# A transformer block on eight cores: the second member's cross norm and queries moved ahead of the first cross scores, signals per tile of columns, one wait ahead of each doubling

## Chip, cores and metric

One Trainium2 chip, 8 cores in two dies of four. Each core computes two of the 16 batch rows ("members") and shares nothing with the others. The metric is the device time of the slowest core in microseconds (us).

## The reference

x is (16, 112, 320), the context (16, 375, 192), all float32. Heads: 20 of width 16. The feed-forward part goes to 2 x 1280 columns and back.

```python
h1 = _ln(x, n1_g, n1_b)
x = _attn(h1, h1, q1, k1, v1, o1_w, o1_b, heads) + x        # self attention over 112 tokens
h2 = _ln(x, n2_g, n2_b)
x = _attn(h2, context, q2, k2, v2, o2_w, o2_b, heads) + x   # cross attention over 375 tokens
h3 = _ln(x, n3_g, n3_b)
a, g = jnp.split(h3 @ ff_w1 + ff_b1, 2, axis=-1)
return a * jax.nn.gelu(g, approximate=False) @ ff_w2 + ff_b2 + x
```

`_attn` is softmax attention with scale 1/4; `_ln` is a layer norm with gain and bias.

## The kernel before

**Engines.** Every engine's work is written out by hand as one straight list of steps, and semaphores tie the lists together. TensorE (PE) has the matmuls and transposes. VectorE (DVE) has norm statistics, maxima over keys, splits, divisions, residuals and gates. ScalarE (ACT) has exponentials, GELU and many copies out of PSUM. GpSimd (POOL) has the power -1/2 of each norm's variance; SyncE (SP) issues the loads in order, and two of them wait for a count of `doubled` (lines 255 and 258).

**PSUM as a table of uses.** `USES` (lines 54 to 85) names each use of a PSUM bank or pair of banks, its place (b0 to b7, or the pairs Sa, Sb, Fa, Fb), and the earlier uses that must have been emptied before it. `claim` on PE waits for these, `fill` signals that it can be read, `empty` that it has been read. The order of the table is the order on PE.

**Norms.** `norm_stats` (line 815) and `norm_scale` (line 822) on VectorE, with `norm_rstd` (line 1046) on GpSimd in between, make the normalised rows `z`. `norm_turn` (line 274) transposes them on PE in three pieces, and `norm_columns` (line 674 on ScalarE, line 831 on VectorE) applies gain and bias while it copies them into `hT`, in three tiles `kt`. Only for the first norm does each of the first two tiles signal `columns_ready`; the other norms' readers wait for the last tile. For the first norm the steps are `norm_turn(0, 0)`, `keep_busy(2)`, `norm_turn(0, 1)`, `keep_busy(1)` on PE (lines 529 to 532); `keep_busy` issues matmuls on a tile of ones that nobody reads. On VectorE the buffer of maxima `mx` is cleared (line 964) just ahead of `norm_columns(0, 1)`.

**Maxima.** The scores are computed transposed, so the maximum over keys has to be known before: for each of ten cross units k (five groups of four heads for each of the two members) PE makes the scores in the plain orientation (`cross_max`, line 379, four matmuls of 375 columns, one for each row group r), and VectorE reduces each (`take_cross_maxima`, line 871). When two units are reduced, `double_maxima` (line 883) copies them beside themselves, after it has waited for the release of each of the eight reductions, its own engine's; `cross_turn` (line 359) transposes the result on PE, `round_negmax` on ScalarE and `split_negmax` on VectorE make the negated maxima `negmax` from it.

**Scores and values.** `cross_scores(k, ahead)` (line 407) puts the shift by `negmax` (line 395) and the transposed scores (line 402) into the banks of Sa and then Sb, and the maxima matmuls of unit `ahead` between them. `exps` on ScalarE (line 731) makes exponentials of either half, and `cross_values` (line 437) multiplies them by the values into use `pc{k}`. In PE's list (lines 592 to 669) member 1's norm is turned after the first scores, and its queries are projected (`project_queries`, line 479) after `cross_values(0)` and a bare `cross_maxima(4)`, ahead of the second turn:

```python
                cross_turn(0)
                cross_maxima(2)
                cross_scores(0)
                norm_turn(1, 1)
                cross_scores(1, 3)
                cross_values(0)
                cross_maxima(4)
                project_queries(1)
                cross_turn(1)
                cross_values(1)
```

ScalarE makes member 1's columns between the exponentials of units 0 and 1, and copies its queries (`take_cross_queries`, line 703) in the turn of unit 1 (lines 789 to 804). `norm_turn(1, 1)` also turns the row `b1`.

**Feed-forward.** `feed_up` (line 490) multiplies columns of `hT` by the first weights, tiles 0 and 1 first (line 500, for j = 0 and 1), tile 2 after these (line 508); `feed_down` (line 514) multiplies by the second weights (line 521). Ahead of `feed_up("f00")` PE waits for member 0's third norm to be emptied, ahead of `feed_up("fd3")` for member 1's (lines 639 and 656).

## Time and profile before

| what | us |
|---|---|
| median of 3 runs | 132.12 (131.95 to 132.19) |
| the profiled execution, its own time | 132.07 |
| span of its slowest core | 130.3 (cores: 129.5 to 130.3) |
| PE busy | 123.7 (95% of the span) |
| PE weight loads, beside it | 89.7 |
| VectorE busy | 61.0 |
| ScalarE busy | 41.9 |
| GpSimd busy | 8.2 |

The span runs from the first to the last instruction of a core; the 1.8 us between it and the time lie around it. PE's busy time is that of pipelined matmuls, whose ends are modelled: a matmul's row reaches beyond the start of the next one. The granted clock of PE is 1.000 as a mean on every core (0.999 on core 7). All times below count from the start of the span.

### The profile page before, as it was taken

Reading aid. Unit: us, or ns where it says so; the run is one execution under the profiler, and the core shown is the slowest. Engines: PE = TensorE matmul, PEld = TensorE weight load, DVE = VectorE, ACT = ScalarE, POOL = GpSimd, SP = SyncE. Lnnn points to the kernel's source line nnn. Section 1 sums busy time; section 2 is a strip of 40 time slices with the busy share of each in tenths; the row PEclk is TensorE's granted clock in tenths of the full one; section 3 lists DMA queues with packets and bytes.
Section 4 is the critical chain, followed back from the end, with each engine's and each line's share of the span. In section 5 each row is a group of like instructions: output and inputs, shape, how many; then the busy total and the mean of one; then the engine's idle time right before and its main releaser. Section 6 shows DMA issues by size and latency. Waiting matters only on the chain.

```text
span 130.3 us, 3187 instructions; the slowest of 8 cores (129.5 to 130.3 us)
## 1 busy us (share of the span) xinstructions
PE 123.7 (95%) x1346; PEld 89.7 (69%) x1346; DVE 61.0 (47%) x166; ACT 41.9 (32%) x97; POOL 8.2 (6%) x19
## 2 busy tenths in 40 slices
PE   5989999999999999999999999998999999999990
PEld 2366764767576855586788888778886788778860
DVE  5680257214636448787178876360536302230111
ACT  4030621264253140292455665271511020210110
POOL 0480000000001000100000000040002200000000
PEclk9999999999999999999999999999999999999999
DMA  4899980000499992397000000000000000001001
GB/s 106 182 268 233 240 213 1 0 0 5 97 345 233 269 230 46 66 249 229 12 0 5 0 5 0 5 0 5 0 0 0 5 0 3 0 0 44 5 0 44
DMA packets 5552, 10.24 MB, mean 79 GB/s; under 512 B 1116, under 2 KB 4514, under 8 KB 5154
## 3 DMA queue, kind: packets, MB, share of 16 engines
q1 hardware_dynamic: 5266, 9.88, 30.2%
q8 instruction: 11, 0.18, 0.6%
q10 hardware_dynamic: 272, 0.15, 0.4%
q14 instruction: 3, 0.02, 0.1%
HBM read 9.74 MB, written 0.29 MB: 77 GB/s over the span
## 4 chain that ended last, share of the span: by engine, by line
PE 52%; issue 35%; DVE 7%; DMA 2%; POOL 2%; DVEq 0%; POOLq 0%
PE ps L312 10%; PE ps L500 9%; PE ps L521 8%; PE ps L303 5%; PE ps L320 4%; PE ps L508 3%; DMA x<-in_x 2%; PE ps L374 2%; PE ps L280 2%; DVE mx L862 2%; PE ps L433 2%; PE ps L486 2%; PE ps L337 2%; DVE mx L874 1%; PE ps L383 1%
## 5 line engine op out<-in xcount | busy, mean ns | idle before, releaser
L736 ACT ACTIVATE probs<-ps 125x672 f32<-125x672 f32 (+2 forms) x28 | 18.9, 701 | 18.3 <-PE ps L402 10.4
L874 DVE TENSOR_REDUCE mx<-ps 112x1 f32<-112x375 f32 x40 | 19.6, 542 | 3.9 <-PE ps L383 3.8
L500 PEld LDWEIGHTS ps<-hT,w_s 128*128 128x128 f32 x128 | 17.6, 192 | 2.3 <-issue 1.1
L500 PE MATMUL ps<-hT,w_s 128*128 128x112 f32 (+1 forms) x128 | 18.7, 297 | 0.4 <-issue 0.4
L383 PE MATMUL ps<-k2T,q2T 32*112 32x375 f32 x80 | 15.3, 505 | 0.2 <-ACT q2T L710 0.2
L932 DVE SCALAR_TENSOR_TENSOR uT<-ps,b_s,gl 128x112 f32<-128x112 f32 (+1 forms) x16 | 5.0, 357 | 19.2 <-ACT gl L752 19.2
L752 ACT ACTIVATE gl<-ps,b_s 128x112 f32<-128x112 f32 (+1 forms) x16 | 5.2, 373 | 27.0 <-PE ps L508 27.0
L402 PE MATMUL ps<-q2T,k2T 32*125 32x112 f32 x240 | 13.7, 273 | 0.0
L402 PEld LDWEIGHTS ps<-q2T,k2T 32*125 32x125 f32 x240 | 13.0, 183 | 0.0
L521 PE MATMUL ps<-w_s,uT 128*112 128x320 f32 x40 | 12.2, 444 | 0.0
L1048 POOL TENSOR_TENSOR rstd<-var_eps,neghalf 112x1 f32<-112x1 f32 x6 | 3.5, 576 | 91.8 <-DVE var_eps L820 91.8
L521 PEld LDWEIGHTS ps<-w_s,uT 128*112 128x112 f32 x40 | 6.6, 176 | 3.3 <-issue 0.3
L320 PE MATMUL ps<-ctxT,wkv_s 128*128 128x375 f32 (+1 forms) x24 | 8.6, 488 | 0.0
L312 PE MATMUL ps<-wkv_s,ctxT 128*125 128x320 f32 (+1 forms) x24 | 7.8, 445 | 0.0
L447 PE MATMUL ps<-probs,v_s 125*17 125x112 f32 x240 | 7.7, 261 | 0.0
L383 PEld LDWEIGHTS ps<-k2T,q2T 32*112 32x112 f32 x80 | 5.8, 170 | 2.5 <-issue 1.4
L272 PE MATMUL ps<-warm 128*128 128x512 bf16 x13 | 5.8, 603 | 1.5 <-DVE warm L954 1.5
L303 PE MATMUL ps<-hT,wkq_s 128*128 128x224 f32 (+3 forms) x36 | 6.8, 369 | 0.4 <-DVE hT L836 0.4
L395 PE MATMUL ps<-negmax,row_of 32*125 32x336 bf16 x40 | 6.7, 336 | 0.0
L303 PEld LDWEIGHTS ps<-hT,wkq_s 128*128 128x128 f32 (+3 forms) x36 | 4.9, 171 | 2.3 <-issue 2.3
L508 PE MATMUL ps<-hT,w_s 64*128 64x112 f32 (+1 forms) x64 | 6.3, 314 | 0.0
L447 PEld LDWEIGHTS ps<-probs,v_s 125*17 125x17 f32 x240 | 5.2, 97 | 1.4 <-issue 0.8
(92 smaller groups left out, 145.6 us busy)
## 6 DMA issues: line engine op xcount, KB each, us to landing
w_s<-in_w SPq DMA_DIRECT2D x1, 2560.0 KB, 13.3
w_s<-in_w SPq DMA_DIRECT2D x1, 1600.0 KB, 8.4
w_s<-in_w SPq DMA_DIRECT2D x2, 640.0 KB, 16.6
wkq_s<-in_wkq SPq DMA_DIRECT2D x2, 320.0 KB, 6.1
wvo_s<-in_wvo SPq DMA_DIRECT2D x1, 640.0 KB
wqo_s<-in_wqo SPq DMA_DIRECT2D x2, 320.0 KB
ctxT<-in_ctx_t SPq DMA_DIRECT2D x2, 187.5 KB, 6.2
wkv_s<-in_wkv SPq DMA_DIRECT2D x1, 320.0 KB, 8.1
```

Of the source, the lines that this page charges most:

```text
L303: mm = pe.matmul(ps[p:p + m, psum.bank(use), 0:T], wkq_s[0:r, kt, c:c + m], hT[0:r, kt], start=kt == 0, stop=kt == KT - 1)
L312: mm = pe.matmul(ps[0:count, psum.bank(use), 0:D], xT[0:r, kt], w[0:r, kt, w0:w0 + D], start=kt == 0, stop=kt == len(rows) - 1)
L320: mm = pe.matmul(ps[:, psum.bank(use), 0:J], wkv_s[0:r, kt, 128 * m:128 * m + 128], ctxT[0:r, b, kt], start=kt == 0, stop=kt == 1)
L383: mm = pe.matmul(ps[0:N, psum.bank(use), 0:J], q2T[rows_of(r), b, g], k2T[rows_of(r), b, g // 2], start=True, stop=True)
L395: pe.matmul(ps[0:JW, r, 0:JT * N], row_of[rows_of(r), k % 2:k % 2 + 1].broadcast_to([RG, JW]), negmax[rows_of(r), TURNS.index(f"tm1{k // 2 ...
L402: mm = pe.matmul(ps[0:JW, r, jt * N:jt * N + N], k2T[rows_of(r), b, g // 2, jt * JW:jt * JW + JW], q2T[rows_of(r), b, g], start=False, sto ...
L447: mm = pe.matmul(ps[RG * r:RG * r + VW, psum.bank(use), 0:N], v2s[:, b, jt, c], probs[0:JW, slot, r, jt * N:jt * N + N], start=jt == 0, st ...
L500: pe.matmul(ps[:, psum.bank(use) + half, j * w:j * w + w], w1_s[:, kt, half * F + 128 * (2 * i + j):half * F + 128 * (2 * i + j) + 128], h ...
L508: mm = pe.matmul(ps[:, psum.bank(use) + half, j * w:j * w + w], w1_s[p, 2, half * F + 128 * (2 * i + j):half * F + 128 * (2 * i + j) + 128 ...
L521: mm = pe.matmul(ps[0:N, psum.bank(use), 0:D], uT[:, b, i, j * N:j * N + N], w2_s[:, 2 * i + j], start=first and j == 0, stop=last and j == 1)
L736: psum.empty(act.activation(probs[0:keys, slot_of(name), 2 * half:2 * half + 2, 0:width], ps[0:keys, 2 * half:2 * half + 2, 0:width], ACT. ...
L874: psum.empty(dve.tensor_reduce(mx[:, maxima_of(f"tm1{k // 2}"), r, k % 2:k % 2 + 1], ps[0:N, psum.bank(use), 0:J], AX.X, ALU.max), use)
```

## The change

Five things are edited.

- **Signals per tile.** `norm_columns` signals `columns_ready` after tiles 0 and 1 for every norm, not for the first alone. A helper `wait_columns(n, b, kt)` waits for one tile; `project_queries` waits tile by tile in its first pass, and `feed_up` takes `fresh`, the member whose third norm is new, and waits tile by tile for it ("f00" for member 0, "fd3" for member 1).
- **Order of member 1's cross norm and queries.** On VectorE `norm_stats(1, 1)` goes ahead of the maxima of unit 1, and `norm_scale(1, 1)` between its two halves; `take_maxima_of(2)` goes ahead of `split_negmax("tm10")`. On PE `norm_turn(1, 1)` goes ahead of `cross_turn(0)`, `project_queries(1)` ahead of the first `cross_scores`, and the maxima of units 3 and 4 go beside the scores of units 0 and 1. On ScalarE the columns, the copy of b1 and the query copies go ahead of the first exponentials.
- **One wait.** `double_maxima` waits for the last of its reductions only; VectorE makes them in order.
- **Start.** `keep_busy(2)` becomes `keep_busy(1)`, and the clearing of `mx` goes behind `norm_columns(0, 1)`.
- **Table.** `USES` is put in the new order, and from n11 on to f00 many of the uses in b4 to b7 get another bank.

```diff
--- before.py
+++ after.py
@@ -63,25 +63,25 @@
     ("n10", "b5", "o00"), ("ta01", "b7", "w10"), ("tb01", "b4", "pd1"), ("w11", "b6", "pe1"), ("q0", "b5", "n10"),
     ("c11", "b7", "ta01"), ("tc01", "b6", "w11"), ("x0r2", "b2", "se1b"), ("x0r3", "b3", "se1b"), ("x0r0", "b0", "se1a"),
     ("x0r1", "b1", "se1a"), ("o01", "b4", "tb01"), ("x1r2", "b5", "q0"), ("x1r3", "b6", "tc01"), ("x1r0", "b7", "c11"),
-    ("x1r1", "b0", "x0r0"), ("w12", "b1", "x0r1"), ("c12", "b2", "x0r2"), ("tm10", "b3", "x0r3"), ("x2r2", "b5", "x1r2"),
-    ("x2r3", "b6", "x1r3"), ("x2r0", "b7", "x1r0"), ("x2r1", "b4", "o01"), ("s0a", "Sa", "x1r1 w12"), ("s0b", "Sb", "c12 tm10"),
-    ("n11", "b5", "x2r2"), ("x3r2", "b6", "x2r3"), ("x3r3", "b7", "x2r0"), ("s1a", "Sa", "s0a"), ("s1b", "Sb", "s0b"),
-    ("x3r0", "b4", "x2r1"), ("x3r1", "b6", "x3r2"), ("pc0", "b7", "x3r3"), ("x4r2", "b4", "x3r0"), ("x4r3", "b5", "n11"),
-    ("x4r0", "b6", "x3r1"), ("x4r1", "b7", "pc0"), ("q1", "b4", "x4r2"), ("tm11", "b5", "x4r3"), ("pc1", "b6", "x4r0"),
-    ("x5r2", "b7", "x4r1"), ("x5r3", "b5", "tm11"), ("s2a", "Sa", "s1a"), ("s2b", "Sb", "s1b"), ("x5r0", "b4", "q1"),
...
-    ("tb11", "b2", "s9b"), ("tc11", "b0", "ta11"), ("f02", "Fb", "f00"), ("o11", "b1", "pc9"), ("acc0", "b3", "s9b"),
-    ("n21", "b2", "tb11"), ("fd3", "Fa", "f01"), ("fd4", "Fb", "f02"), ("f10", "Fa", "fd3"), ("acc1", "b0", "tc11"),
-    ("f11", "Fb", "fd4"), ("f12", "Fa", "f10"),
...
+    ("x1r1", "b0", "x0r0"), ("w12", "b1", "x0r1"), ("c12", "b2", "x0r2"), ("n11", "b1", "w12"), ("tm10", "b3", "x0r3"),
+    ("x2r2", "b5", "x1r2"), ("x2r3", "b6", "x1r3"), ("x2r0", "b7", "x1r0"), ("x2r1", "b0", "x1r1"), ("q1", "b4", "o01"),
+    ("x3r2", "b5", "x2r2"), ("x3r3", "b6", "x2r3"), ("s0a", "Sa", "x2r1 n11"), ("s0b", "Sb", "c12 tm10"),
+    ("x3r0", "b7", "x2r0"), ("x3r1", "b4", "q1"), ("x4r2", "b5", "x3r2"), ("x4r3", "b6", "x3r3"), ("s1a", "Sa", "s0a"),
+    ("s1b", "Sb", "s0b"), ("x4r0", "b7", "x3r0"), ("x4r1", "b4", "x3r1"), ("pc0", "b5", "x4r2"), ("tm11", "b6", "x4r3"),
+    ("pc1", "b7", "x4r0"), ("x5r2", "b4", "x4r1"), ("x5r3", "b5", "pc0"), ("s2a", "Sa", "s1a"), ("s2b", "Sb", "s1b"),
+    ("x5r0", "b6", "tm11"), ("x5r1", "b7", "pc1"), ("x6r2", "b4", "x5r2"), ("x6r3", "b5", "x5r3"), ("s3a", "Sa", "s2a"),
+    ("s3b", "Sb", "s2b"), ("x6r0", "b6", "x5r0"), ("x6r1", "b7", "x5r1"), ("tm12", "b4", "x6r2"), ("pc2", "b5", "x6r3"),
...
+    ("f01", "Fa", "pc8 n20"), ("tb11", "b2", "s9b"), ("tc11", "b0", "ta11"), ("f02", "Fb", "f00"), ("o11", "b1", "pc9"),
+    ("acc0", "b3", "s9b"), ("n21", "b2", "tb11"), ("fd3", "Fa", "f01"), ("fd4", "Fb", "f02"), ("f10", "Fa", "fd3"),
+    ("acc1", "b0", "tc11"), ("f11", "Fb", "fd4"), ("f12", "Fa", "f10"),
...
@@ -286,6 +286,13 @@
                 def member(b):
                     return hT[:, :, b * N:b * N + N]
 
+                def wait_columns(n, b, kt):
+
+                    if kt < KT - 1:
+                        pe.wait_ge(columns_ready[b], (KT - 1) * n + kt + 1)
+                    else:
+                        psum.wait_emptied(pe, f"n{n}{b}")
+
                 def project_keys_queries(blocks):
 
                     for i in blocks:
@@ -293,10 +300,7 @@
                     for kt, r in enumerate(BIASED):
                         pe.wait_ge(wkq_loaded[kt], 16)
                         for b in MEMBERS:
-                            if kt < KT - 1:
-                                pe.wait_ge(columns_ready[b], kt + 1)
-                            else:
-                                psum.wait_emptied(pe, f"n0{b}")
+                            wait_columns(0, b, kt)
                         for i in blocks:
                             use = f"kq{i}"
                             for p, c, m in KQ_BLOCKS[i]:
@@ -479,15 +483,17 @@
                 def project_queries(b):
 
                     use = f"q{b}"
-                    psum.wait_emptied(pe, f"n1{b}")
                     psum.claim(pe, use)
                     for m in range(KT):
                         for kt, r in enumerate(BIASED):
+                            if m == 0:
+                                wait_columns(1, b, kt)
                             mm = pe.matmul(ps[:, psum.bank(use), m * N:m * N + N], wqo_s[0:r, kt, 128 * m:128 * m + 128],
                                            member(b)[0:r, kt], start=kt == 0, stop=kt == KT - 1)
                     psum.fill(mm, use)
 
-                def feed_up(use, parts=(0, 1)):
+                def feed_up(use, parts=(0, 1), fresh=None):
+
 
                     i, members = next((i, members) for name, i, members in FEEDS if name == use)
                     if 0 in parts:
@@ -496,11 +502,15 @@
                     w = len(members) * N
                     for j in parts:
                         for kt in range(2):
+                            if j == 0 and fresh is not None:
+                                wait_columns(2, fresh, kt)
                             for half in range(2):
                                 pe.matmul(ps[:, psum.bank(use) + half, j * w:j * w + w],
                                           w1_s[:, kt, half * F + 128 * (2 * i + j):half * F + 128 * (2 * i + j) + 128], hT[:, kt, c],
                                           start=kt == 0 and j == 0, stop=False)
                     if 1 in parts:
+                        if fresh is not None:
+                            wait_columns(2, fresh, KT - 1)
                         for j in range(2):
                             for half in range(2):
 
@@ -527,7 +537,7 @@
                 keep_busy(10)
                 pe.wait_ge(const_loaded, 32)
                 norm_turn(0, 0)
-                keep_busy(2)
+                keep_busy(1)
                 norm_turn(0, 1)
                 keep_busy(1)
                 pe.wait_ge(zero_row_set, 1)
@@ -594,16 +604,15 @@
                 cross_maxima(1)
                 context_values(1, 2)
                 context_keys(1, 2)
+                norm_turn(1, 1)
+                cross_turn(0)
+                cross_maxima(2)
+                project_queries(1)
+                cross_scores(0, 3)
+                cross_scores(1, 4)
                 for jt in range(JT):
                     psum.wait_emptied(pe, f"w0{jt}")
-                cross_turn(0)
-                cross_maxima(2)
-                cross_scores(0)
-                norm_turn(1, 1)
-                cross_scores(1, 3)
                 cross_values(0)
-                cross_maxima(4)
-                project_queries(1)
                 cross_turn(1)
                 cross_values(1)
                 psum.wait_emptied(pe, "q1")
@@ -636,8 +645,7 @@
                 norm_turn(2, 0)
                 cross_values(8)
                 pe.wait_ge(w1_loaded, 48)
-                psum.wait_emptied(pe, "n20")
-                feed_up("f00")
+                feed_up("f00", fresh=0)
                 psum.wait_emptied(pe, "pc8")
                 heads_turn(1, 1, 0)
                 cross_values(9)
@@ -653,8 +661,7 @@
                 feed_down(0, 0, first=True)
                 norm_turn(2, 1)
                 feed_down(0, 1)
-                psum.wait_emptied(pe, "n21")
-                feed_up("fd3")
+                feed_up("fd3", fresh=1)
                 feed_up("fd4")
                 feed_down(0, 2)
                 feed_down(0, 3)
@@ -678,7 +685,7 @@
                     for kt, r in enumerate(ROWS):
                         ins = act.activation(hT[0:r, kt, b * N:b * N + N], ps[0:r, psum.bank(use), kt * N:kt * N + N],
                                              ACT.Identity, scale=lnc[0:r, n, kt, 0:1], bias=lnc[0:r, n, kt, 1:2])
-                        if n == 0 and kt < KT - 1:
+                        if kt < KT - 1:
                             ins.then_inc(columns_ready[b], 1)
                     psum.empty(ins, use)
 
@@ -785,19 +792,18 @@
                 take_context_keys(1, 1)
                 take_values("w12", v2s[:, 1, 2])
                 take_context_keys(1, 2)
+                psum.wait_filled(act, "n11")
+                norm_columns(1, 1)
+                act.copy(b1_s[:], ps[:, psum.bank("n11"), 3 * N:3 * N + 2 * FT]).then_inc(b1_turned, 1)
                 round_negmax("tm10")
+                take_cross_queries(1)
                 for k in range(len(CROSS)):
                     exps(f"s{k}", 0, JW, JT * N)
                     if k in (3, 5, 7):
                         round_negmax(f"tm1{k // 2 + 1}")
                     exps(f"s{k}", 1, JW, JT * N)
-                    if k == 0:
-                        psum.wait_filled(act, "n11")
-                        act.copy(b1_s[:], ps[:, psum.bank("n11"), 3 * N:3 * N + 2 * FT]).then_inc(b1_turned, 1)
-                        norm_columns(1, 1)
                     if k == 1:
                         take_heads("pc0", 0, [0])
-                        take_cross_queries(1)
                         round_negmax("tm11")
                         take_heads("pc1", 0, [1])
                     if 3 <= k < 9:
@@ -835,7 +841,7 @@
                     for kt, r in enumerate((128, 128, 128) if n == 2 else ROWS):
                         ins = dve.tensor_scalar(hT[0:r, kt, b * N:b * N + N], ps[0:r, psum.bank(use), kt * N:kt * N + N],
                                                 lnc[0:r, n, kt, 0:1], lnc[0:r, n, kt, 1:2], ALU.mult, ALU.add)
-                        if n == 0 and kt < KT - 1:
+                        if kt < KT - 1:
                             ins.then_inc(columns_ready[b], 1)
                     psum.empty(ins, use)
 
@@ -878,12 +884,12 @@
                         take_cross_maxima(k, r)
 
                 def double_cross_maxima(p):
-                    double_maxima(f"tm1{p}", 2, [f"x{k}r{r}" for k in (2 * p, 2 * p + 1) for r in range(4)])
+                    double_maxima(f"tm1{p}", 2, [f"x{k}r{r}" for k in (2 * p, 2 * p + 1) for r in (2, 3, 0, 1)])
 
                 def double_maxima(turn, groups, uses):
 
-                    for use in uses:
-                        psum.wait_emptied(dve, use)
+
+                    psum.wait_emptied(dve, uses[-1])
                     m = mx[:, maxima_of(turn)]
                     dve.tensor_copy(m[:, :, 8:8 + groups], m[:, :, 0:groups])                       .then_inc(doubled, 1)
 
@@ -961,9 +967,9 @@
                     norm_stats(0, b)
                 for b in MEMBERS:
                     norm_scale(0, b)
-                dve.memset(mx[:], 0.0).then_inc(maxima_cleared, 1)
                 dve.wait_ge(const_loaded, 32)
                 norm_columns(0, 1)
+                dve.memset(mx[:], 0.0).then_inc(maxima_cleared, 1)
                 make_masks()
                 take_keys(0)
                 take_keys(2)
@@ -996,12 +1002,15 @@
                 heads_columns(0, 1)
                 take_maxima_of(0)
                 add_residual(0, 1)
-                take_maxima_of(1)
+                norm_stats(1, 1)
+                take_cross_maxima(1, 2)
+                take_cross_maxima(1, 3)
+                norm_scale(1, 1)
+                take_cross_maxima(1, 0)
+                take_cross_maxima(1, 1)
                 double_cross_maxima(0)
-                norm_stats(1, 1)
+                take_maxima_of(2)
                 split_negmax("tm10")
-                norm_scale(1, 1)
-                take_maxima_of(2)
                 take_maxima_of(3)
                 double_cross_maxima(1)
                 take_maxima_of(4)
```

## Rows read from the trace of the kernel before

**Rows 1.** The page: PE busy, and its granted clock in 40 slices.

```profile
PE 123.7 (95%) x1346; PEld 89.7 (69%) x1346; DVE 61.0 (47%) x166; ACT 41.9 (32%) x97; POOL 8.2 (6%) x19
...
PEclk9999999999999999999999999999999999999999
```

**Rows 2.** Timeline of PE, core 0 (start us, us, line, operation).

```profile
6.67 0.94 PE L272 MATMUL ps<-warm 128*128 128x512 bf16 x2
7.45 0.45 PE L280 MATMUL ps<-eye,z 112*128 112x112 f32 x3
```

**Rows 3.** Timeline of PE, core 5, start.

```profile
7.39 0.51 PE L280 MATMUL ps<-eye,z 112*128 112x112 f32 x3
...
8.56 0.43 PE L303 MATMUL ps<-hT,wkq_s 128*128 128x224 f32 x1 [0.44 <-DVE hT L836]
```

**Rows 4.** Timeline of VectorE, core 5, start.

```profile
6.77 0.56 DVE L828 TENSOR_SCALAR z<-x,mv,rstd 112x320 f32<-112x320 f32 x1 [0.45 <-POOL rstd L1048]
```

**Rows 5.** Timeline of VectorE, core 0, the first self doubling.

```profile
21.45 1.16 DVE L869 TENSOR_REDUCE mx<-ps 112x4 f32<-112x448 f32 x2
22.74 0.18 DVE L888 COPY mx<-mx 112x20 f32<-112x20 f32 x1
```

**Rows 6.** Timeline of VectorE, core 0, maxima and norm of member 1.

```profile
50.68 1.91 DVE L874 TENSOR_REDUCE mx<-ps 112x1 f32<-112x375 f32 x4 [0.39 <-PE ps L383]
52.92 0.17 DVE L888 COPY mx<-mx 112x8 f32<-112x8 f32 x1 [0.33 <-DVE mx L874]
53.00 0.49 DVE L816 BATCH_NORM_STATS2 stats<-x 112x6 f32<-112x320 f32 x1
...
54.55 0.45 DVE L828 TENSOR_SCALAR z<-x,mv,rstd 112x320 f32<-112x320 f32 x1
```

**Rows 7.** Chain that ended last, 50.5 to 54.6 us: a wait instruction.

```profile
52.63 0.05 DVEq L140
```

**Rows 8.** Timeline of PE, core 0, 51 to 75 us.

```profile
51.70 1.43 PE L320 MATMUL ps<-ctxT,wkv_s 128*128 128x375 f32 x4
53.35 0.45 PE L356 MATMUL ps<-eye,mx 112*128 112x112 f32 x2 [0.22 <-DVE mx L888]
53.72 0.90 PE L383 MATMUL ps<-k2T,q2T 32*112 32x375 f32 x8
...
59.35 1.32 PE L383 MATMUL ps<-k2T,q2T 32*112 32x375 f32 x8
60.97 2.23 PE L486 MATMUL ps<-hT,wqo_s 128*128 128x112 f32 x18 [0.29 <-DVE mx L874]
...
64.32 1.08 PE L383 MATMUL ps<-k2T,q2T 32*112 32x375 f32 x3 [0.20 <-ACT q2T L710]
64.94 0.35 PE L395 MATMUL ps<-negmax,row_of 32*125 32x336 bf16 x2
...
71.83 0.77 PE L447 MATMUL ps<-probs,v_s 125*17 125x112 f32 x24
72.53 0.57 PE L383 MATMUL ps<-k2T,q2T 32*112 32x375 f32 x2
...
74.17 0.47 PE L356 MATMUL ps<-eye,mx 112*128 112x112 f32 x2
```

**Rows 9.** Timeline of ScalarE, core 0: columns of member 1, exponentials.

```profile
56.99 1.11 ACT L679 ACTIVATE hT<-ps,lnc 128x112 f32<-128x112 f32 x3
...
66.03 1.44 ACT L736 ACTIVATE probs<-ps 125x672 f32<-125x672 f32 x2 [1.47 <-PE ps L402]
```

**Rows 10.** Timeline of PE, core 0, where feed-forward units start.

```profile
88.27 2.01 PE L500 MATMUL ps<-hT,w_s 128*128 128x112 f32 x16 [0.44 <-issue]
...
101.11 1.24 PE L521 MATMUL ps<-w_s,uT 128*112 128x320 f32 x4
102.36 1.97 PE L500 MATMUL ps<-hT,w_s 128*128 128x224 f32 x9
```

**Rows 11.** Timeline of VectorE, columns of member 0, third norm.

```profile
87.17 0.99 DVE L836 TENSOR_SCALAR hT<-ps,lnc 128x112 f32<-128x112 f32 x3 [0.60 <-PE ps L280]
```

18 rows, old and new, of the table USES are left out of this document.

## The prediction

> **What bounds the kernel.** I read the page first: the span is 130.3 us and PE is busy for 123.7 of it, while VectorE has 61.0 and ScalarE 41.9 [rows 1]. So PE's own queue sets the end, and a change is worth only what it takes out of that queue: either matmul time, or stretches in which PE waits. Those stretches are short and spread out, so I then read the timeline, engine by engine, in five places: the start, the doubling of the self maxima, the stretch from 50 to 75 us where the second member's cross queries are made, and the two places where the feed-forward part waits for fresh columns. The reader is to compare starts with starts: a busy PE row ends with a modelled tail, which covers a wait of up to some 0.4 us.
>
> **The start (one warming matmul fewer, the clearing of mx behind the columns).** On core 0 the two warming matmuls between the transposes start at 6.67 and the next transposes at 7.45, 0.78 us for two, the lower of PE's two speeds [rows 2]. On core 5, warm by then, the transposes at 7.39 wait for VectorE, whose scaled rows are done at 6.77 + 0.56 = 7.33, and the first projection starts at 8.56 [rows 3, 4]; core 0 is no later. So the matmul taken out frees core 0 by about 0.25 us (its transposes can begin at 7.10, but run at the lower speed), and core 5 by nothing. The slowest core counts, and core 5 becomes that: I take 0.0, with 0.0 and 0.25 as ends. The clearing (0.48 on VectorE) moves behind the columns of the second member and ahead of the masks, which ScalarE needs only for the projections, over 4 us later: nothing, and 0.5 us if that cover went.
>
> **One wait ahead of a doubling copy.** A cross doubling waits for eight releases of its own earlier reductions. At 52.92 the copy starts 0.33 after the last reduction's end [rows 6]; the chain shows three wait instructions in between, the first at 52.63 [rows 7], and with one wait the copy would stand there. So each of five cross doublings comes 0.29 earlier. The self doublings have four and two waits: the first copy starts 0.13 after the reductions (21.45 + 1.16 to 22.74) [rows 5], so it gains 0.09, the second one about 0.06. PE waits for both self copies (they stand right behind its last context projection), so 0.15 goes to the end. The cross copies are counted in the next part; of the last three none is awaited.
>
> **The stretch from 50 to 72 us.** I use the clock of the trace of before and follow PE through the new order.
> - VectorE: the residual of member 1 is added by 50.29 (VectorE idles 0.39 from there to 50.68), so statistics (0.49), mean and variance (two small steps) run from 50.33 to about 51.2, and two maxima follow to about 52.1. The power on GpSimd is back by then (statistics to scaled rows took 1.55, 53.00 to 54.55), so the rows are scaled from 52.07 to 52.52 instead of from 54.55 [rows 6]. The other two maxima end at 53.43, the copy runs 53.46 to 53.63. Before, it ended at 53.09: the first doubling is *later* by 0.55, for the norm's 1.3 us ahead of it less the 0.29.
> - PE ends context keys at 51.70 + 1.28 = 52.98 and turns the norm at once (0.44, bias row included), then waits for the copy until 53.90 (as before 0.26 behind its end), some 0.45; before it waited 0.37 for the copy, until 53.35 [rows 8]. The four maxima matmuls of unit 2 (0.83) end at 55.11.
> - The columns of member 1 come from ScalarE at 53.72, 1.11 for three [rows 9]; the last is there at 54.96. The query projection starts without a wait and takes 2.0 (2.23 with tail [rows 8]): 57.10.
> - The scores of unit 0 with the maxima of unit 3: the negated maxima of the first pair follow four reductions (1.91, from 55.2, since the matmuls' tails end 0.90 after their start) and the rounding's split (0.4), and are there at 57.49, so 0.3 of wait, absorbed in part by the maxima matmuls beside it. Such a unit takes 1.64 undisturbed (72.53 to 74.17) [rows 8]: end about 59.0.
> - Unit 1 with the maxima of 4, right behind it: its second half needs the exponentials of unit 0, which start 1.10 after the shift (64.94 to 66.03) and take 1.44 for two halves [rows 8, 9]. That costs some 0.7: end 61.1. The query copies of member 1 on ScalarE (57.3 to 58.4) lie just ahead of these exponentials, and hide beside the score matmuls; if they did not, 0.2.
> - Values 0, turn, values 1 (0.70, 0.32, 0.70): 62.8. Here unit 2 starts, which started at 64.32 before. Gone are the eight matmuls at 59.35 as a stage of their own (they took 1.61 until 60.97, against 0.88 from 53.72), the wait for a bank before the projection at 60.97, and the waits for queries and for negated maxima around 64.32 [rows 8]. Unit 2 now meets negated maxima at 63.0 and ends at 64.5, unit 3 at 66.6 (0.6 of wait for exponentials, as before), turn and values 67.8, unit 4 from its shift at 68.24 to 69.8.
> - Before, the same point was 71.83 [rows 8]. So this stretch gives 2.0.
> Bounds: the waits removed between 59.35 and 64.94 alone, without any gain behind them, are 0.7 + 0.5 + 0.5 = 1.7, less 0.1 lost at the turn and 0.3 + 0.3 of new waits: 1.0 as the low end. With neither of the two new waits it is 2.6. I take 2.0, as the walk gives it. From unit 4 on PE and VectorE go round in a loop that the change doesn't touch, so nothing more comes and nothing is given back. Of the queues passed, SP's holds the load of the second feed-forward weights behind the first cross doubling: it starts 0.55 later and lands over 30 us ahead of its use; GpSimd's power is the next thing in its own. The banks change names there, but each is still claimed behind a user that has long left.
>
> **Signals per tile of columns.** With the first feed-forward unit PE idles 0.44 by the row, 0.51 from starts, since a row of values lasts 0.77 but its follower starts after 0.70 [rows 8, 10]. The columns run on VectorE from 87.17 for 0.99 [rows 11], so the first third is there at 87.7, when PE is free (87.76), the second at 88.0, when its third matmul is due. All of 0.50 goes. At 102.36 four matmuls started 101.11 and stand (1.24 - 0.43) / 3 = 0.27 apart, so PE was free at 102.19: 0.17 goes [rows 10]. The signals ride on instructions that exist. The added waits on PE, if each cost a separate wait instruction in the open, would be seven of 0.05, 0.35 in all; they stand ahead of weight loads behind running matmuls, so I take 0.
>
> **Sum.** 0.0 + 0.15 + 2.0 + 0.50 + 0.17 = 2.8. The profiled execution took 132.07 us (130.3 plus 1.8 around it), the median shown is 132.12, so it stands for the runs: 132.07 - 2.85 = **129.2 us**.
>
> **Rivals.**
> - *A new wait takes half of it.* Two score units now follow each other with no values between, and ScalarE has the query copies ahead of the first exponentials. If units 0 and 1 lose 0.5 each beyond the walk, the stretch gives 1.0: 130.2. For it: unit 3 behind unit 2 showed such a wait already. Against: the walk has 1.0 of such waits in it. Chance 0.24.
> - *The start counts too.* If the slowest core is one of those at the lower speed until 7.4 us, 0.25 more: 128.9. The order of cores varies with the arrival of x. Chance 0.10.
> - *The change doesn't do what it says.* The norm ahead of the doubling delays all negated maxima, and the loop of maxima, turn and scores, not the queries, was the bound: the stretch gives 0.2, and only the signals and the self copies are left: 131.1. Against it is the row at 60.97, where PE waits, with the maxima of unit 4 already issued. Chance 0.06.
> - *Slower: the clock.* PE, which gets denser on all eight cores, is granted less of it. 122 us of the end hang on PE; from a mean granted clock of 122 / (122 + 2.8 + 0.3) = 0.975 down the gain is gone, and at 0.95 it is 129.2 + 6.4 = 135.6. Against it: the page shows nine tenths or more of the clock in every slice with PE busy at 95% [rows 1]. Chance 0.03. The Trainium skill, "TensorE: Matmul & The Clock Gate", Part 1, says that a die with three or more cores on dense matmuls is held to 13/16 of the full clock; by that rule the new kernel would take about 157 us (an estimate from that page), and this kernel, with eight busy cores, would have shown it already, which its trace doesn't.
>
> **Numbers.** The forecast has 0.57, the rivals 0.43. A difference of 0.2% (0.26 us) is about what a measurement of this kernel can tell from none. Faster by more: all but the clock and a mishap that just cancels, 0.95; within: 0.02; slower: 0.03. The range takes in the start (0.25 down), the stretch from 1.1 to 2.4, and waits on PE that cost up to 0.3: 128.5 to 130.4, with the third and fourth rival outside.
>
> **What would show it.** Right: the transposes of the second member's cross norm stand ahead of the first cross turn, near 53; PE waits some 0.45 ahead of that turn; unit 2 starts 1.4 us earlier, after taking out 0.15 that all gain ahead of it; the copy follows the reductions by 0.04; no idle time ahead of the first feed-forward unit. Wrong: first projection still waiting for a step that I call covered, PE idle ahead of unit 1's shift by over 1 us, exponentials starting later than 1.2 after a shift, or a clock below 1.00.

## The result, and the profile after

The changed kernel takes **130.33 us** (median of 4 runs, 129.34 to 131.09) against 132.12 (131.95 to 132.19): a ratio of 0.9863, 95% interval 0.9836 to 0.9889. That is faster, and inside the range, but 1.1 us above the forecast of 129.2. The four times form two pairs: 129.34 and 129.63, 131.04 and 131.09. So the first view to read is spans and granted clock by core, of the profiled execution (131.09):

```profile
core 0: 126.7 us, clock 1.000
core 1: 127.3 us, clock 0.997
core 2: 129.1 us, clock 0.984
core 3: 126.8 us, clock 1.000
```

Seven cores end at 126.7 to 127.3, where before they ended at 129.5 to 130.3; core 2 ends at 129.1 and sets the time. The page is that of core 2, and its clock row differs from [rows 1] in two slices near the start:

```profile
PE 122.8 (95%) x1345; PEld 89.8 (70%) x1345; DVE 60.7 (47%) x166; ACT 42.3 (33%) x97; POOL 8.2 (6%) x19
...
PEclk9985999999999999999999999999999999999999
```

The windows of core 2 around there (columns: window, its length, busy time and count of each engine, then the granted clock, DMA share, GB/s), and then the same of core 0:

```profile
5.00:9.00 4.00, 2.61 (x13) 1.11 (x12) 2.77 (x10) 1.11 (x3) 3.21 (x6) 1.00 0.96 238
9.00:12.40 3.40, 3.40 (x12) 2.12 (x10) 1.44 (x9) 0.00 (x0) 0.82 (x3) 0.50 1.01 273
12.40:17.00 4.60, 4.60 (x27) 3.29 (x25) 0.78 (x2) 1.15 (x4) 0.00 (x0) 1.00 1.09 263
```

```profile
9.00:12.40 3.40, 3.40 (x21) 2.18 (x20) 0.68 (x6) 0.00 (x0) 0.13 (x1) 1.00 1.06 240
```

Core 2 is at the 1.2 GHz level from 9.00 to 12.40: PE is busy throughout, but starts 12 matmuls where core 0 starts 21. What came ahead of it, PE's timeline of core 2:

```profile
4.45 1.38 PE L272 MATMUL ps<-warm 128*128 128x512 bf16 x3
6.56 0.48 PE L280 MATMUL ps<-eye,z 112*128 112x112 f32 x3 [0.73 <-DVE z L834]
6.87 0.38 PE L272 MATMUL ps<-warm 128*128 128x512 bf16 x1
7.48 0.51 PE L280 MATMUL ps<-eye,z 112*128 112x112 f32 x3 [0.22 <-DVE z L834]
7.82 0.38 PE L272 MATMUL ps<-warm 128*128 128x512 bf16 x1
8.64 8.40 PE L307 MATMUL ps<-hT,wkq_s 128*128 128x224 f32 x36 [0.44 <-DVE hT L842]
16.97 1.33 PE L316 MATMUL ps<-wvo_s,hT 128*112 128x320 f32 x4
```

Three waits in a row (0.73, 0.22, 0.44), with little work between them. They can't be the whole reason: core 4 of the same execution has three like them and isn't slowed (its projections take 6.76 as on core 0).

```profile
6.12 0.48 PE L280 MATMUL ps<-eye,z 112*128 112x112 f32 x3 [0.78 <-DVE z L834]
7.03 0.51 PE L280 MATMUL ps<-eye,z 112*128 112x112 f32 x3 [0.22 <-DVE z L834]
8.20 6.76 PE L307 MATMUL ps<-hT,wkq_s 128*128 128x224 f32 x36 [0.44 <-DVE hT L842]
```

The two differ in when the clock had risen, at 5.59 on core 2 and at 4.59 on core 4; one pair of cores doesn't show that this decides. On core 2 the projections take 16.97 - 8.64 = 8.33 us, where core 0 takes 14.52 - 7.83 = 6.69. The 1.64 between them is the whole excess of core 2: counted from its first projection it ends after 120.46 us, the others after 118.81 to 118.85.

For the rest I read **core 0**, and count from each kernel's first projection (7.83 here, 8.56 before), since the start itself varies with the arrival of x. Its timeline of PE, from the context keys to unit 4 (some lines left out):

```profile
50.88 1.43 PE L324 MATMUL ps<-ctxT,wkv_s 128*128 128x375 f32 x4
52.14 0.45 PE L280 MATMUL ps<-eye,z 112*128 112x112 f32 x3
52.52 0.23 PE L283 MATMUL ps<-eye,b_rows 20*128 20x20 f32 x1
52.84 0.47 PE L360 MATMUL ps<-eye,mx 112*128 112x112 f32 x2
53.24 0.90 PE L387 MATMUL ps<-k2T,q2T 32*112 32x375 f32 x8
54.07 2.26 PE L491 MATMUL ps<-hT,wqo_s 128*128 128x112 f32 x18
...
56.45 0.35 PE L399 MATMUL ps<-negmax,row_of 32*125 32x336 bf16 x2
...
60.32 0.77 PE L451 MATMUL ps<-probs,v_s 125*17 125x112 f32 x24
61.02 0.47 PE L360 MATMUL ps<-eye,mx 112*128 112x112 f32 x2
61.43 0.77 PE L451 MATMUL ps<-probs,v_s 125*17 125x112 f32 x24
62.13 0.57 PE L387 MATMUL ps<-k2T,q2T 32*112 32x375 f32 x2
62.31 0.35 PE L399 MATMUL ps<-negmax,row_of 32*125 32x336 bf16 x2
...
68.98 0.77 PE L451 MATMUL ps<-probs,v_s 125*17 125x112 f32 x24
```

The transposes stand ahead of the turn, the query projection is at 54.07 instead of 60.97 [rows 8], and the scores of unit 4 end at 68.98, 61.15 after the first projection; before it was 71.83 - 8.56 = 63.27. VectorE's timeline there, to be held against [rows 6]:

```profile
51.22 0.44 DVE L834 TENSOR_SCALAR z<-x,mv,rstd 112x320 f32<-112x320 f32 x1
51.58 1.00 DVE L880 TENSOR_REDUCE mx<-ps 112x1 f32<-112x375 f32 x2
52.61 0.17 DVE L894 COPY mx<-mx 112x8 f32<-112x8 f32 x1
```

The copy follows the reductions by 52.61 - 52.58 = 0.03, instead of 0.33. And where the feed-forward part begins (compare [rows 10]) PE no longer idles:

```profile
84.22 0.77 PE L451 MATMUL ps<-probs,v_s 125*17 125x112 f32 x24
84.92 1.26 PE L508 MATMUL ps<-hT,w_s 128*128 128x112 f32 x9
...
97.79 1.24 PE L531 MATMUL ps<-w_s,uT 128*112 128x320 f32 x4
98.87 0.92 PE L508 MATMUL ps<-hT,w_s 128*128 128x224 f32 x4
```

The milestones of one undisturbed core of each kernel, us from its first projection (e3, e4 and e13 are experiments below):

| milestone | before | after | e3 | e4 | e13 |
|---|---|---|---|---|---|
| first cross maxima | 38.51 | 38.41 | 38.40 | 38.51 | 38.50 |
| first cross turn | 44.79 | 45.01 | 44.39 | 45.40 | 45.19 |
| unit 4 done | 63.27 | 61.15 | 62.60 | 61.77 | 61.37 |
| first feed-forward unit | 79.71 | 77.09 | 78.53 | 78.26 | 77.31 |
| unit fd3 | 93.81 | 91.05 | 92.48 | 92.44 | 91.26 |
| end | 121.73 | 118.85 | 120.31 | 120.33 | 119.07 |

On an undisturbed core the change is worth 121.73 - 118.85 = 2.88 us; on a core like core 2 the start takes 1.64 of it back.

Not all of the 2.88 reaches the time. The time less the span of the slowest core, which was 1.8 us in the profile before, has a mean of 1.77 to 1.81 us in every kernel with eight waits ahead of a cross doubling (before, e2, e4, e13) and of 1.88 to 2.04 in every one with the single wait (after, e1, e3, e7, e8, e10, e11, e12, e14, e15). So some 0.2 us of what the single wait saves inside the span comes back outside it. The traces start and end with the span, and why the time around it grows stays open.

Of all executions, one of e10 (148.08 us, cores 0 to 3 at a granted clock of 0.826 to 0.865) and one of e11 (151.4 us, cores 2 and 3 at 0.825 and 0.812), each with a die or half of one at a much lower clock, are left out of the comparisons in this document.

### The profile page after: what moved, and what is told of

Same layout as the page of the kernel before. It is cut to its first block, busy times and chain, and to the rows that moved or that the text cites. A ratio compares the mean times of both kernels' runs of the same rounds, so it can differ in the third digit from the quotient of the medians.

```text
span 129.1 us, 3163 instructions; the slowest of 8 cores (126.7 to 129.1 us)
## 1 busy us (share of the span) xinstructions
PE 122.8 (95%) x1345; PEld 89.8 (70%) x1345; DVE 60.7 (47%) x166; ACT 42.3 (33%) x97; POOL 8.2 (6%) x19
## 4 chain that ended last, share of the span: by engine, by line
PE 51%; issue 35%; DVE 7%; DMA 3%; POOL 2%; POOLq 0%; DVEq 0%
PE ps L508 9%; PE ps L316 9%; PE ps L531 8%; PE ps L307 7%; PE ps L324 4%; PE ps L518 3%; DMA x<-in_x 3%; PE ps L378 2%; POOL rstd L1057 2%; DVE mx L868 2%; PE ps L437 2%; PE ps L491 2%; PE ps L341 2%; DVE mx L880 1%; PE ps L280 1%
## 5 line engine op out<-in xcount | busy, mean ns | idle before, releaser
L307 PE MATMUL ps<-hT,wkq_s 128*128 128x224 f32 (+3 forms) x36 | 8.4, 436 | 0.4 <-DVE hT L842 0.4
L307 PEld LDWEIGHTS ps<-hT,wkq_s 128*128 128x128 f32 (+3 forms) x36 | 5.8, 201 | 3.0 <-issue 2.9
L272 PE MATMUL ps<-warm 128*128 128x512 bf16 x12 | 5.1, 579 | 1.5 <-DVE warm L960 1.5
```

What stands on the lines that cost most here:

```text
L307: mm = pe.matmul(ps[p:p + m, psum.bank(use), 0:T], wkq_s[0:r, kt, c:c + m], hT[0:r, kt], start=kt == 0, stop=kt == KT - 1)
```

## Experiments

Theory: all of the gain is in the new order, the copy's wait and the signals, and the two pairs of times are the missing warming matmul: TensorE's clock is lost in the start of some core in some executions. Rival: the late core is something that any kernel meets. Times are medians, ratios are to the kernel before on the same chip.

**e1: two warming matmuls again.**

```diff
                 norm_turn(0, 0)
-                keep_busy(1)
+                keep_busy(2)
                 norm_turn(0, 1)
```

> The changed kernel with the second warming matmul put back between the first two norm transposes; all else as changed. Theory 1 (the missing matmul leaves PE so idle in its first 9 us that the clock of one core falls back to 1.2 GHz for some 3.4 us in about half of the executions, at a price of 1.6 us): every core's mean granted clock is 0.995 or more in every execution, all times lie within 0.4 us of each other, median 129.4, and no execution is near 131. Theory 2 (the clock falls because PE waits less later on, the denser stretches): one core at 0.984 to 0.987 in about half of the executions again, times of both kinds, 129.4 and 131.0.

129.44 us (129.3 to 129.51, 4 runs), ratio 0.9799 [0.9785, 0.9812]; every core has 0.997 or more. None of the four is near 131.

**e2: the start alone.** The kernel before with one warming matmul fewer, and the clearing of mx behind the columns.

> The kernel before with the start's two edits alone: one warming matmul fewer between the transposes, the clearing of mx behind the columns. Theory 1: two kinds of execution, some at 132.0 (no gain, since the slowest core's transposes wait for the scaled rows and not for PE) and some at 133.6 with one core at a mean clock of 0.984 to 0.987. Theory 2: all at 132.0, clock 1.000. If the start were worth 0.25 us on the slowest core, the lower kind would be 131.9 or less.

132.02 us, ratio 1.0002 [0.9978, 1.0026]. Of 12 runs 11 are at 131.81 to 132.35, one is at 133.76, its core 0 with clock 0.986 and a span of 132.0. So the start gives nothing where it goes well, and the one late execution lost 1.7 us.

**e10: the changed kernel once more.**

> The changed kernel once more, unaltered, for more executions. Theory 1 (with one warming matmul fewer, the 1.2 GHz level comes back for some 3.4 us on one core in part of the executions): between a fifth and a half of them at 131.0 with one core at 0.984 to 0.987, the others at 129.3 to 129.6. Rival (the two slow executions of four were something of that chip or hour): none, all at 129.4.

129.59 us, ratio 0.9792 [0.9739, 0.9845], four runs at 129.25 to 129.61 and one at 130.49 (core 1 at 128.5, its clock 1.000). The late core was rarer here than in the first four runs.

**e8: no warming matmul between the transposes.**

```diff
                 norm_turn(0, 0)
-                keep_busy(1)
                 norm_turn(0, 1)
```

> The changed kernel without any warming matmul between the first two norm transposes (the one behind them stays). Theory 1: cores at 0.984 to 0.987 in more of the executions than with one, in half or more of them, each at 131.0; the others at 129.3 to 129.5, as the transposes wait for the scaled rows. Rival: no more than with one.

Five of 6 runs had one to four late cores (130.51 to 131.96), the sixth took 129.17; ratio 0.9841 [0.9775, 0.9907]. Its trace shows two forms of a late core. Windows of the profiled run, core 5, then core 1:

```profile
8.30:10.70 2.40, 2.35 (x6) 2.19 (x7) 1.84 (x10) 0.00 (x0) 1.17 (x4) 0.50 1.00 272
10.70:14.10 3.40, 3.40 (x17) 2.19 (x17) 0.00 (x0) 0.00 (x0) 0.00 (x0) 0.85 1.09 216
```

```profile
10.70:14.10 3.40, 3.40 (x12) 2.05 (x11) 0.13 (x2) 0.00 (x0) 0.00 (x0) 1.00 1.09 234
```

Core 5 falls back at 8.29 and returns at 11.70 (span 128.8). Core 1 starts as few matmuls as at the 1.2 GHz level although the column says 1.00: its first change of clock in the trace is at 14.06, and ahead of a first change this view counts 1.00. It rises late rather than falling back (span 130.2). Counts of matmuls tell what the clock column doesn't.

**e7: three warming matmuls behind the second transposes**, one in between as in the changed kernel.

> The changed kernel with three warming matmuls instead of one behind the second transposes, where PE waits 0.4 us for the columns, and still one between the transposes. Theory 1, if all that counts is how much PE does before the first projection: no core under 0.995, 129.4 in every execution; on a core at the low level until 7.4 us the three take up to 0.9 us and may delay it by 0.1. If the place counts and not the amount: executions at 131.0 again.

129.6 us, ratio 0.981 [0.9756, 0.9865]: four runs at 129.35 to 129.67, and two at 130.69 and 130.84 with core 4 late at a clock of 1.000; its profile has the rise at 10.46. So three matmuls behind the transposes don't rule late cores out.

**e12: e1 once more**, for its frequency.

> The changed kernel with two warming matmuls between the two members' transposes, once more, since the claim is about how often a core is late. Theory: no core's clock is below 0.99 and none is late in its start; 129.3 to 129.6 in every execution. Rival (the late start is chance and two matmuls help little): about one execution in three at 130.5 to 131.1.

129.55 us (129.2 to 129.73), ratio 0.9804 [0.9783, 0.9825], no late core.

**e14: more warming still.**

```diff
-                keep_busy(10)
+                keep_busy(12)
...
                 norm_turn(0, 1)
-                keep_busy(1)
+                keep_busy(2)
```

> The kernel with two warming matmuls in between, with twelve instead of ten ahead of the first transposes and two instead of one behind the second. Theory: TensorE's start is then covered on every core, nothing is late, and the warming behind the transposes delays the first projection by at most 0.2 us on the cores whose columns come early: 129.4 to 129.6. Rival: the transposes are on the path that sets the end, and two more matmuls ahead of them push the whole kernel by 0.4: 129.8.

129.59 us (129.57 to 129.64), ratio 0.9811 [0.9795, 0.9827]. Nothing lost and nothing gained; the four runs lie closest together of all.

Over all the executions whose spans I have, and leaving out e11 and e14, those with a core over 1.1 us behind the middle one: 3 of 64 with two warming matmuls in between, 6 of 27 with one, 5 of 6 with none. This pools runs of different hours. All three with two are of the kernel before, beside e7, e8 and e10; there they are 3 of 11, against 3 of 11 with one and 5 of 6 with none. In all other runs they are 0 of 53 with two, 3 of 16 with one. So late cores aren't the changed start's alone. That taking out both matmuls makes them frequent is shown; that taking out one does is likely, but leans on runs made at different times.

**e3: signals and the single wait without the new order.**

```diff
-                        if n == 0 and kt < KT - 1:
+                        if kt < KT - 1:
...
-                for k in (2 * p, 2 * p + 1) for r in range(4)])
+                for k in (2 * p, 2 * p + 1) for r in (2, 3, 0, 1)])
...
-                    for use in uses:
-                        psum.wait_emptied(dve, use)
+                    psum.wait_emptied(dve, uses[-1])
```

> The kernel before with the signals per tile and the single wait of the doublings, but the old start and the old order. By the steps of the prediction 132.12 - 0.15 (self copies) - 0.67 (two feed-forward waits) and, where PE waited 0.37 for the first cross copy, another 0.29: 131.0, clock 1.000 throughout. If the signals cost what they give (added waits on PE, 0.05 each), 131.5 or more.

130.83 us, ratio 0.9902 [0.9888, 0.9916]. In the table it has gained 0.67 at unit 4, 1.18 at the first feed-forward unit, 1.33 at fd3 and 1.42 at the end.

**e4: the new order alone** (the start, the eight waits and the whole-norm waits as before).

> The changed kernel's order of member 1's norm, queries and maxima (with its table of banks), but the old start, eight waits ahead of a cross doubling, and the wait for whole norms. By the steps of the prediction the stretch gives 2.0, less up to 0.29 for the first cross copy that is late again: 130.1 to 130.4. If the single wait is what makes the order work, 131 or more. Clock 1.000 by theory 1; by theory 2 (denser work) it falls on one core in some executions.

130.58 us, ratio 0.9884 [0.9868, 0.9899], a little above what I gave. It has gained 1.50 at unit 4 and 1.40 at the end. Alone, order is 1.50, and waits with signals are 0.67, of the 2.12 that the kernel gains up to there: they add up.

**e13: e1 with the waits for all releases back (eight at a cross doubling, four and two at the self doublings), in the changed order of waits.**

```diff
-                    psum.wait_emptied(dve, uses[-1])
+                    for use in uses:
+                        psum.wait_emptied(dve, use)
```

> The same kernel with the eight waits ahead of each doubling of the cross maxima back in place of one. On the old order the single wait and the signals took 0.67 us out of the stretch from 50 to 72 us. Theory: on the new order the eight waits again stand between the last reduction and the copy for 0.33 us each time, and every pair of units has such a doubling ahead of its scores: the stretch is 0.5 us longer, 129.95 in all. Rival 1: the new order hides the waits, as PE has more scores queued ahead of the shift: 129.45. Rival 2: each of the five doublings passes its 0.29 us on: 130.8.

129.46 us, ratio 0.9806 [0.9788, 0.9825]: not told apart from e1 (129.44) and e12 (129.55) by time. Timelines of VectorE, the last of e13 and then of e4, around the first cross doubling:

```profile
51.61 1.00 DVE L880 TENSOR_REDUCE mx<-ps 112x1 f32<-112x375 f32 x2
52.74 0.17 DVE L895 COPY mx<-mx 112x8 f32<-112x8 f32 x1
```

```profile
51.88 1.00 DVE L880 TENSOR_REDUCE mx<-ps 112x1 f32<-112x375 f32 x2
53.20 0.17 DVE L895 COPY mx<-mx 112x8 f32<-112x8 f32 x1 [0.33 <-ACT k2T L722]
```

The copy comes 0.13 behind the reductions in e13, 0.32 in e4, 0.03 in the changed kernel. Both e13 and e4 have eight waits. The last reduction is that of unit 1's r = 1. In e4 and before, its release is sixth in the list, and three wait instructions, 0.05 long and 0.10 apart, stand from there to the copy; in e13 it is last in the list, one such instruction is left (at 52.65), and no other stands between the reduction's end and the copy. So of 0.30 the order of the list is worth 0.2 and the number of waits 0.1. Inside the span the number of waits is worth 119.07 - 118.85 = 0.22, 0.10 of it at the self doublings; outside the span e13 has 1.78 against 1.95 and 2.01 in e1 and e12, and so nothing of it is left in the time. The time is what the first rival gave, but by this sum and not because waits were hidden; my theory (0.5 again) was wrong.

**e11: the norm of member 1 behind the first doubling**, on e1. VectorE's program:

```diff
-                norm_stats(1, 1)
-                take_cross_maxima(1, 2)
-                take_cross_maxima(1, 3)
-                norm_scale(1, 1)
-                take_cross_maxima(1, 0)
-                take_cross_maxima(1, 1)
+                take_maxima_of(1)
                 double_cross_maxima(0)
+                norm_stats(1, 1)
+                norm_scale(1, 1)
```

> The changed kernel with two warming matmuls, and VectorE's statistics and scaling of member 1's cross norm back behind the maxima of unit 1 and their doubling; PE's and ScalarE's new order stays. Left is what the earlier norm is worth: PE, at the end of the context keys, waits for the scaled rows until some 1.6 us later instead of going on, and saves the 0.25 that it waits ahead of the first turn now: 129.4 + 1.3 = 130.7. Rival, that the early norm costs as much at the first doubling as it gives: 129.4 to 129.7.

135.06 us, ratio 1.0187 [1.0105, 1.0268]: slower than the kernel before. By core:

```profile
core 2: 132.2 us, clock 0.974
core 3: 128.3 us, clock 1.000
```

Core 3 shows the loss from the wait alone: its end is 120.51 from the first projection, 1.66 later than without it (I had expected 1.3). Core 2 loses 3.1 more: its end is 123.64 from the first projection. PE's timeline of core 2, and its windows:

```profile
51.58 1.43 PE L324 MATMUL ps<-ctxT,wkv_s 128*128 128x375 f32 x4
54.63 0.77 PE L280 MATMUL ps<-eye,z 112*128 112x112 f32 x3 [1.63 <-DVE z L834]
```

```profile
56.00:60.00 4.00, 4.00 (x20) 2.73 (x20) 2.13 (x5) 1.04 (x5) 0.00 (x0) 0.50 0.93 271
60.00:66.00 6.00, 5.84 (x90) 5.16 (x92) 3.09 (x9) 3.13 (x6) 0.00 (x0) 0.87 0.29 97
```

PE waits 1.63 us behind its modelled tail (1.8 between starts, less the work), and the clock goes to the 1.2 GHz level 0.1 us behind its end. Five of eight cores do so (0, 2, 4, 6, 7), 0.1 to 2.2 us behind the wait and for 6.8 to 10.2 us; cores 1, 3 and 5, with the same wait, don't. It isn't a matter of the core: in the next execution (135.06 us) cores 1, 3 and 5 have 0.961 or 0.962, and 4 and 6 have 1.000.

**e15: e11 with seven warming matmuls in that wait.**

```diff
                 context_keys(1, 2)
+                psum.wait_emptied(pe, "x0r3")
+                for _ in range(7):
+                    pe.matmul(ps[:, psum.bank("tm10"), 0:512], warm[:, 0:128], warm[:], start=True, stop=True)
                 norm_turn(1, 1)
```

> The kernel whose second member's norm waits until the copied maxima are doubled, with seven 128x512 matmuls on the warming zeros ahead of the transposes that wait for the scaled rows, so that TensorE works through most of the 1.8 us in which it stood still before. Theory: the clock fell on five cores because TensorE stood still; with that time filled no core falls, all eight have 0.99 or more, and the time is what the undisturbed cores of that kernel showed, 131.2 to 131.5, as the wait itself stays. Rival (the clock falls because of what follows, the burst of scores and reductions): the same cores fall, and the time stays at 135.

130.99 us (130.88 to 131.08), ratio 0.9916 [0.9899, 0.9933], all cores at 0.996 or more with spans of 128.1 to 129.1. PE's timeline, core 0 (the record of one of the seven is missing):

```profile
51.37 1.43 PE L324 MATMUL ps<-ctxT,wkv_s 128*128 128x375 f32 x4
52.85 1.46 PE L609 MATMUL ps<-warm 128*128 128x512 bf16 x6
54.42 0.51 PE L280 MATMUL ps<-eye,z 112*128 112x112 f32 x3
```

Counted from the first projection the transposes come no earlier than in e11 (54.42 - 8.32 = 46.10 in both), and 4 us are back. So the clock falls because PE stands still, not because of what follows, which is the same in both; seven matmuls that compute nothing save 4 us. (The time is 0.2 below what I gave.)

## Why the prediction was right or wrong

- **The stretch from 50 to 72 us: right.** Forecast 2.0, measured 2.12 - 0.10 (gained ahead of it) = 2.02. On the clock of before (add 0.73 for the start and 0.10 for the self doublings): projection at 54.90 (walk 55.11), first shift 57.28 (projection's end 57.10), end of unit 1 61.15 (61.1), unit 2 62.96 (62.8), its shift 63.14 (63.0), unit 4 68.25 (68.24), end 69.81 (69.8). Misses inside: PE waited 0.25 instead of 0.45 ahead of the turn, and the query projection took 2.19 and not 2.0; they cancel, which is luck. I had let the turn start 0.26 behind the copy's end, as before. It starts 0.06 behind it; the change had also moved three waits of PE (for `w0`) from right ahead of the turn to behind the scores. That these are the 0.2 is likely, as e3, which keeps them there, has the turn 0.42 behind the copy's start, and e4, which doesn't, 0.23; no run moves them alone. What e4 and e3 add is the split: order 1.5, waits and signals 0.6.
- **The single wait: right in size (0.30 against 0.29), half right in cause.** I read three wait instructions in the chain [rows 7] and put the time down to their number. Two thirds are the order in which the releases are named, which the change altered in the same edit (e13). Against eight waits in the new order the single one shows nothing in the time (129.46 in e13, 129.44 and 129.55 in e1 and e12).
- **The self doublings: 0.15 forecast, 0.10 measured** (38.51 to 38.41 in the table).
- **The signals: right.** 0.50 at the first unit, as forecast, and 0.15 for 0.17 at fd3; the added waits on PE cost nothing that shows.
- **The start: wrong, and most of the miss.** The step that failed reads "The slowest core counts, and core 5 becomes that: I take 0.0, with 0.0 and 0.25 as ends." It asked only whether the matmul taken out freed a queue, and not what that matmul was for. The 0.0 itself holds where no core is late (e2: 132.02). But a core can fall behind, by 1.64 us in the profiled execution. The median with one matmul is 130.33, with two 129.44 and 129.55 (e1, e12): 0.8 to 0.9 of the 1.1 us. None of the 21 executions of e1, e12, e13, e14 and e15 has such a late core, and e8 with no matmul in between has it in 5 of 6; for one against two the counts above are thinner.
- **The 1.8 us around the span: held fixed, and the rest of the miss.** With the single wait they are 2.0, which leaves some 0.2 less of the gain, as said above. (The sum adds up to 2.82 where 2.85 is taken off: 0.03.)
- **The median in the range is partly luck.** It lies between two undisturbed and two late times, and 0.07 below the upper end; the range was made for waits and not for the clock.
- **The rival on the clock** had the resource, but the wrong mechanism: a denser PE. Outside the start the undisturbed cores of the changed kernel are granted 1.000 at 95% busy. What cost clock was PE standing still or doing little (in e11 shown, in the start argued from e8), which I gave no chance and no price. The Trainium skill, "TensorE: Matmul & The Clock Gate", Part 1, says that the slow state is the default and that activity releases it; e11 and e15 agree (five cores at 0.961 to 0.974, and none once the wait was filled). Its rule that three or more cores of a die on dense matmuls get 13/16 of the clock, which I weighed, doesn't show in the executions compared here: undisturbed cores, 95% busy, have 0.996 to 1.000.
- **"A new wait takes half"** didn't happen, though its 130.2 is close to the median: the number agrees by accident. From the projection's end at 57.09 on the clock of before, units 0 and 1 took 4.06 together, 4.0 in the walk.
- Not settled: why some cores fall and others with the same waits don't; why the time around the span grew; and whether the three late runs of the kernel before start late too, as none of them has a profile. That the late cores of the unprofiled runs are late in the start is argued from their clock and span alone.

The best version is the changed kernel with its second warming matmul (e1, e12): 129.5 us, ratio 0.980. By time it is level with e13 (129.46) and e14 (129.59).

## What to carry to other kernels

A matmul that computes nothing may hold the clock: before one is taken out, or a wait is lengthened that leaves TensorE standing, ask for each core what it does to the granted clock, and look at every core in several executions. With eight cores the slowest sets the time: here a late core in 6 of 27 executions is one core in some thirty-six. Where an engine waits for several releases, name the one that comes last at the end of the list. Naming it alone, where it implies the others, saved 0.2 us inside the span and nothing in the time here: judge such a gain by the time, too.

## What the runs showed of the hardware

- Between stretches of dense work one wait of 1.8 us was enough for the clock to fall, on five of eight cores, for 6.8 to 10.2 us, at a cost of 2.7 to 4.0 us each (ends of 123.20 to 124.52 from the first projection against 120.51). I had expected nothing beyond the wait.
- In the start it can fall back (core 2: up at 5.59, down at 9.01, up at 12.42) or rise late (10.46 in e7, 14.06 in e8, where all cores of the kernel before rise between 4.50 and 7.50 in its profile). The mean clock of a core shows the first form as 0.984 to 0.987, and the second as 1.000.
- Eight waits on one engine's own releases cost 0.1 or 0.3 us ahead of the copy, by their order (e13, e4).
